# The product from 64 to 1024 in split float32r

### Which function is being tuned?

```python
def _L0_ffn_ref(x, U1, V1, b1, U2, V2, b2):     # x (4, 2048, 256), U1 (256, 64), V1 (64, 1024)
    P = jnp.einsum('bsd,dr->bsr', x, U1)        # 256 -> 64
    H = jax.nn.gelu(jnp.einsum('bsr,rf->bsf', P, V1) + b1, approximate=True)   # 64 -> 1024
    Q = jnp.einsum('bsf,fr->bsr', H, U2)        # 1024 -> 64
    return jnp.einsum('bsr,rd->bsd', Q, V2) + b2

x = _layernorm(x + _L0_attn_ref(x, ...))
x = _layernorm(x + _L0_ffn_ref(x, ...))
```

### What was edited?

V1 is split once, on VectorE ahead of the last stage, into a high part rounded to float32r and the rest. `low1` is no longer one tile of two halves but two tiles of 512 columns: `low1_parts` has the high part in partitions 0 to 63 and the low part in 64 to 127, and `low1_again` has the high part again in partitions 64 to 127. ScalarE makes the high parts with four copies of 64x256 in place of one of 128x256, and VectorE makes the low part with two subtractions of 64x256 (`lower_parts`), which stand behind the statistics of the residual sums. Each f is now one float32r product of 512 columns over 128 rows (both parts of `low1` times the high part of V1), and one over 64 rows (the high part of `low1` times the low part of V1), the latter in pairs of an even and an odd f in the two halves of the rows. To make room `res`, `o` and `low2` lie in the memory that the attention probabilities had. The diff without the declarations of tiles and semaphores, of which `low1_parts` and `low1_again` are [128, 512], `v1_high` and `v1_low` [128, 1024]:

```diff
...
@@ -956,6 +959,8 @@
 
         for t in range(RT):
             nc.vector.bn_stats(stats[which][:, t, :], src[:, t, :]).then_inc(stat_made[which], 1)
+        if which == 1 and n + 1 <= LAST:
+            lower_parts(dve, n + 1)
         dve.wait_ge(stat_made[which], (n + 1) * RT)
         for t in range(RT):
             last = nc.vector.bn_aggr(mean_var[which][:, t, :], stats[which][:, t, :])
@@ -1043,7 +1048,23 @@
         project(pe, n, 0)
         project(pe, n, 1)
 
+    def split_v1(dve):
+
+        dve.wait_ge(constants_in, 16 * CONSTANTS)
+        nc.vector.tensor_copy(exact(v1_high[:, :]), v1_sb[:, :]).then_inc(v1_split, 1)
+        dve.wait_ge(v1_split, 1)
+        nc.vector.tensor_tensor(exact(v1_low[:, :]), v1_sb[:, :], v1_high[:, :], ALU.subtract).then_inc(v1_split, 1)
+
+    def lower_parts(dve, n):
+
+        for i, part, rows in halves:
+            high = (low1_parts, low1_again)[i]
+            dve.wait_ge(low1_copied, 4 * n + 2 * (i + 1))
+            nc.vector.tensor_tensor(exact(low1_parts[RANK:2 * RANK, rows]), low1_ps[part, 0:HN], high[part, rows],
+                                    ALU.subtract).then_inc(low1_lowered, 1)
+
     def start_rows(dve):
+        split_v1(dve)
         nc.vector.memset(minus_half[:, :], -0.5).then_inc(const_set, 1)
         nc.vector.memset(eps[:, :], EPS).then_inc(const_set, 1)
         dve.wait_ge(sums_in, 16)
@@ -1102,25 +1123,30 @@
                 def lower(n):
                     pe.wait_ge(yT_copied, n + 1)
                     if n > 0:
-                        pe.wait_ge(low1_copied, n)
+                        pe.wait_ge(low1_copied, 4 * n)
+                        pe.wait_ge(low1_lowered, 2 * n)
                     for c in range(KC):
                         for i, part, rows in halves:
                             last = nc.tensor.matmul(low1_ps[part, 0:HN], u1_sb[:, c, :], yT[:, c, rows],
                                                     start=(c == 0), stop=(c == KC - 1))
                     last.then_inc(low1_made, 1)
 
-                def widen(n, f):
-                    if f % 2 == 0:
+                def widen(n, group):
+
+                    for f in group:
                         if f >= 4:
 
-                            pe.wait_ge(gelu_done, n * FB + f - 2)
+                            pe.wait_ge(gelu_done, n * FB + f - 3)
                         elif n > 0:
-                            pe.wait_ge(gelu_done, n * FB - 2 + f)
-                    for i, part, rows in halves:
-                        last = nc.tensor.matmul(h_ps[f // 2 % 2][:, i, f % 2 * HN:(f % 2 + 1) * HN],
-                                                v1_sb[part, f * P:(f + 1) * P], low1[part, :], start=True, stop=True)
-                    if f % 2:
-                        last.then_inc(h_made, 1)
+                            pe.wait_ge(gelu_done, n * FB + f - 3)
+                        nc.tensor.matmul(h_ps[f // 2 % 2][:, f % 2, :], exact(v1_high[:, f * P:(f + 1) * P]),
+                                         exact(low1_parts[:, :]), start=True, stop=False)
+                    for f in group:
+                        part, high = halves[f % 2][1], (low1_parts, low1_again)[f % 2]
+                        last = nc.tensor.matmul(h_ps[f // 2 % 2][:, f % 2, :], exact(v1_low[part, f * P:(f + 1) * P]),
+                                                exact(high[part, :]), start=False, stop=True)
+                        if f % 2:
+                            last.then_inc(h_made, 1)
 
                 def narrow(n):
                     if n > 0:
@@ -1150,13 +1176,14 @@
                     lower(n)
                     if n + 2 <= LAST:
                         project(pe, n + 2, 0)
-                    pe.wait_ge(low1_copied, n + 1)
-                    for f in range(FB // 2):
-                        widen(n, f)
+                    if n == 0:
+                        pe.wait_ge(v1_split, 2)
+                    pe.wait_ge(low1_copied, 4 * (n + 1))
+                    pe.wait_ge(low1_lowered, 2 * (n + 1))
+                    widen(n, range(FB // 2))
                     if n + 2 <= LAST:
                         project(pe, n + 2, 1)
-                    for f in range(FB // 2, FB):
-                        widen(n, f)
+                    widen(n, range(FB // 2, FB))
                     narrow(n)
                     if n + 1 <= LAST:
                         turn(pe, n + 1)
@@ -1169,15 +1196,16 @@
                     act.wait_ge(low1_made, n + 1)
                     if n > 0:
                         act.wait_ge(h_made, n * FP)
-                    nc.scalar.copy(low1[:, :], low1_ps[:, 0:HN]).then_inc(low1_copied, 1)
+                    for i, part, rows in halves:
+                        for copy, high in zip(halves, (low1_parts, low1_again)):
+                            nc.scalar.copy(exact(high[copy[1], rows]), low1_ps[part, 0:HN]).then_inc(low1_copied, 1)
                     if n > 0:
 
                         act.wait_ge(low2_made, n)
                     for f in range(FB):
                         if f % 2 == 0:
                             act.wait_ge(h_made, n * FP + f // 2 + 1)
-                        nc.scalar.activation(hT[:, f, :].rearrange("p (i n) -> p i n", i=2),
-                                             h_ps[f // 2 % 2][:, :, f % 2 * HN:(f % 2 + 1) * HN], ACT.Gelu_apprx_tanh,
+                        nc.scalar.activation(hT[:, f, :], h_ps[f // 2 % 2][:, f % 2, :], ACT.Gelu_apprx_tanh,
                                              bias=b1_col[:, f:f + 1]).then_inc(gelu_done, 1)
                     act.wait_ge(low2_made, n + 1)
                     if n > 0:
@@ -1188,6 +1216,7 @@
 
             @block.vector
             def _(dve):
+                lower_parts(dve, 0)
                 for n in range(LAST + 2):
                     if n > 0:
                         add_ffn(dve, n - 1)
```

More of the change, by code:

```diff
@@ L823, in project_and_feed_forward @@
     v1_sb = sb("v1", [2 * RANK, FF])
+    v1_high, v1_low = sb("v1_high", [2 * RANK, FF]), sb("v1_low", [2 * RANK, FF])
     u2_sb = sb("u2", [P, FB, RANK])
@@ L837, in project_and_feed_forward @@
     y_b2 = two(sb, "y_b2", [P, RT, D])
-    res = sb("res", [P, RT, D])
-    o_sb = two(sb, "o", [P, RT, D])
+    res = h_room[:, 2, 0:RT * D].rearrange("p (t d) -> p t d", d=D)
+    o_sb = [h_room[:, 2 + i, (1 - i) * RT * D:(2 - i) * RT * D].rearrange("p (t d) -> p t d", d=D) for i in range(2)]
     stats = two(sb, "stats", [P, RT, 6])
@@ L844, in project_and_feed_forward @@
     yT = sb("yT", [P, KC, N])
-    low1 = sb("low1", [2 * RANK, HN])
+    low1_parts, low1_again = sb("low1_parts", [2 * RANK, N]), sb("low1_again", [2 * RANK, N])
     hT = h_room[:, 0:2, :].rearrange("p a (f n) -> p (a f) n", n=N)
-    low2 = sb("low2", [2 * RANK, HN])
+    low2 = h_room[:, 3, RT * D:RT * D + HN]
     rows_ps = pairs[0]
@@ L872, in project_and_feed_forward @@
     low1_made = sem("low1_made")
+    v1_split = sem("v1_split")
     low1_copied = sem("low1_copied")
+    low1_lowered = sem("low1_lowered")
     h_made = sem("h_made")
```

### Where does the old version spend its time?

One profiled execution on the slowest core, in us unless ns is written; L12 is line 12 of the kernel. 1 busy time (PEld: TensorE's weight loads), 2 busy tenths in 40 slices (PEclk: granted clock), 3 DMA queues, 4 the chain that ended last, 5 costly groups with the idle time before them and its releaser, 6 DMA issues. The chain is left out here.

```text
span 2832.3 us, 65636 instructions
## 1 busy us (share of the span) xinstructions
PE 2786.7 (98%) x27008; PEld 1306.1 (46%) x27008; DVE 2610.8 (92%) x2728; ACT 2423.4 (86%) x4467; POOL 530.5 (19%) x559
## 2 busy tenths in 40 slices
PE   9898999999999999999999999999999999999998
PEld 7663444444444444444444444444444444445665
DVE  3478999999999999999999999999999999993886
ACT  4347999999999999999999999999999999996444
POOL 2101111111111111111111111111111111103553
PEclk9999999999999999999999999999999999999999
DMA  6655333333333333333323333333333333324551
GB/s 201 210 170 146 94 101 101 99 93 93 95 96 97 99 97 97 101 101 99 93 91 94 97 98 100 95 99 101 101 98 94 94 93 96 94 61 148 146 149 45
DMA packets 216877, 302.81 MB, mean 107 GB/s; under 512 B 33216, under 2 KB 158656, under 8 KB 210144
## 3 DMA queue, kind: packets, MB, share of 16 engines
q1 hardware_dynamic: 216576, 298.61, 34.5%
HBM read 196.29 MB, written 102.76 MB: 106 GB/s over the span
## 5 line engine op out<-in xcount | busy, mean ns | idle before, releaser
L711 DVE TENSOR_REDUCE b_chunk_max<-pair 128x1 f32<-128x1024 f32 x2048 | 2363.4, 1217 | 22.4 <-PE pair L576 13.7
L673 ACT ACTIVATE b_probs<-pair 128x512 f32<-128x512 f32 x4096 | 2217.1, 595 | 155.6 <-PE pair L593 39.1
L606 PE MATMUL pair<-b_probs,b_v 128*32 128x256 f32 x16384 | 1309.6, 391 | 5.1
L593 PE MATMUL pair<-b_q,b_k 54*128 54x512 f32 x4096 | 1258.6, 538 | 0.2 <-ACT b_probs L673 0.2
L576 PE MATMUL pair<-b_k,b_q 54*128 54x512 bf16 x4096 | 797.5, 387 | 19.3 <-DVE b_chunk_max L711 11.0
L593 PEld LDWEIGHTS pair<-b_q,b_k 54*128 54x128 f32 x4096 | 666.3, 190 | 26.7 <-issue 9.9
L576 PEld LDWEIGHTS pair<-b_k,b_q 54*128 54x128 bf16 x4096 | 195.7, 92 | 855.0 <-issue 826.0
L606 PEld LDWEIGHTS pair<-b_probs,b_v 128*32 128x32 f32 x16384 | 324.4, 108 | 518.5 <-issue 274.6
L768 POOL TENSOR_TENSOR b_v<-b_v_room,b_zeros 128x256 f32<-128x256 f32 x64 | 47.0, 734 | 1844.6 <-DMA b_v_room<-v_rows 1758.9
L1179 ACT ACTIVATE b_probs<-pair,c_b_col 128x512 f32<-128x512 f32 x128 | 77.6, 689 | 58.7 <-PE pair L1120 58.5
L753 POOL TENSOR_TENSOR b_coarse<-b_row,b_zeros 128x512 bf16<-128x512 f32 x64 | 81.8, 1279 | 80.0 <-DMA b_row<-rows 42.1
(11 more groups left out here) (65 smaller groups left out, 1004.9 us busy)
## 6 DMA issues: line engine op xcount, KB each, us to landing
fine_parts<-b_fine SPq DMA_DIRECT2D x64, 512.0 KB, 12.4
b_k<-fine_parts SPq DMA_DIRECT2D x128, 256.0 KB
rows<-a_full SPq DMA_DIRECT2D x64, 256.0 KB
b_row<-rows SPq DMA_DIRECT2D x64, 256.0 KB, 11.5
coarse_parts<-b_coarse SPq DMA_DIRECT2D x64, 256.0 KB, 8.3
b_q<-coarse_parts SPq DMA_DIRECT2D x128, 128.0 KB
b_k<-coarse_parts SPq DMA_DIRECT2D x128, 128.0 KB
b_q<-fine_parts SPq DMA_DIRECT2D x128, 128.0 KB
```

Source lines behind the costliest of these rows:

```text
L593: nc.tensor.matmul(banks[bank_of[head, b]], exact(k2[par][a:a + R2, t * P:(t + 1) * P]), exact(q2[par][a:a + R2, j // 2 * N:(j // 2 + 1) * ...
L606: last = nc.tensor.matmul(banks[out_bank[head]][32 * j:32 * j + VW, half * VH:(half + 1) * VH], v2[head % 2][:, t * VW:(t + 1) * VW], prob ...
L673: nc.scalar.activation(probs[:, t % PR, j * N:(j + 1) * N], banks[bank_of[head, b]], ACT.Exp).then_inc(block_read, 1)
L711: nc.vector.tensor_reduce(chunk_max[head % 2][:, c:c + 1], scores1[c % 2][:, :], AX.X, ALU.max).then_inc(chunk_read, 1)
```

### How fast was the old version?

| | before |
|---|---|
| median of 3 runs | 2832.88 us (2831.96 to 2833.45) |
| profiled execution, its own time | 2834.05 us |
| its span | 2832.3 us |
| mean granted TensorE clock | 0.995 |
| TensorE busy | 2786.7 us (98%) |
| VectorE busy | 2610.8 us (92%) |
| ScalarE busy | 2423.4 us (86%) |
| GpSimd busy | 530.5 us (19%) |
| one block of the last stage, 2640.0 to 2654.5 us | TensorE busy 14.46, VectorE 11.70, ScalarE 6.61, GpSimd 8.20 us |

### What was expected?

TensorE was taken to set the last stage's pace. The terms -4 - 1.0 + 3.2 gave -1.8 us; since the 0.7 us wait might be 0.8 to 0.9, the forecast was 2831.8 us, no change, between 2822 and 2843 us.

### What happened to the run time?

Change in run time: +0.64%.

The changed kernel takes 2852.67 us in the median (2847.32 to 2853.0, 4 runs) where the kernel before takes 2832.65 us: a ratio of 1.0064, with a 95% interval of 1.0051 to 1.0076. It is 20 us slower. The profiled execution took 2853.0 us, its span is 2851.2 us and its mean granted clock 0.993.

The account below looks back on a forecast made before the run.

Parts of the forecast that it names:

- 4 us gained in thirteen blocks: Last stage, thirteen blocks: each gains 0.3 us, from 1.0 us saved by the product against a 0.7 us wait.
- 1.0 us gained in the first: First block of the last stage: its subtractions wait for no residual sums, so it keeps the whole saving of 1.0 us.
- 3.2 us lost in the last two: Last two blocks: no projection hides the chain; about 2 us more wait less 0.4 us saving, 1.6 us lost twice.
- nothing for the split of V1: VectorE before the last stage: the split, some 4 us, falls into idle time and costs nothing.
- a gain of 1.0 us a block: Widening product on TensorE: a half block costs 0.93 + 0.50 = 1.43 us instead of 1.93 us, if 64-row pairs overlap.
- the forecast's way to slower: Widening product: 64-row float32r pairs do not overlap, a block saves only 0.1 us, kernel near 2844 us; slower had chance 0.28.
- the product wait 0.7 us in each block: Ahead of the widening product: VectorE's low part is ready at about 2700.9, where the product had started at 2700.23.
- Its own terms, 2697.38 + 1.29 + 1.40 + 0.70: VectorE in one block: start of residual sums, 1.29 us and 1.40 us of work, then two subtractions of 0.35 us each.
- the 0.4 us that the products were to give back there: Last two blocks: 0.4 us of the product's saving remains, since ScalarE sets the rest.

### Why the kernel became slower, and what the forecast missed

The forecast was 2831.8 us, no change, from 2822 to 2843 us; the measured 2852.67 us lies 20 us above the kernel before (2832.65 us). The main cause is the new chain on VectorE ahead of the widening product: TensorE's product waits until residual sums, statistics and then two subtractions are through. In the steady blocks this costs 1.08 us each, by estimate 14 us over thirteen blocks. With the subtractions made for the first block only, and all products and copies kept, the kernel took 2837.61 us beside 2839.46 us for the kernel before, a ratio of 0.9994 (0.9979 to 1.0008), where the changed kernel had been at 1.0064 and 1.0066; in the traces the last stage went from 250.4 us back to 239.2 us (237.3 before). That kernel is not faster than the one before either, though its steady blocks are 0.68 us shorter: in its one trace, of an execution of 2845.55 us, the last two blocks and the end took 45.8 us for 35.5, with four copies ahead of the product and the granted clock at half.

The forecast's sum was 4 us gained in thirteen blocks, 1.0 us gained in the first, 3.2 us lost in the last two and nothing for the split of V1. In the trace the thirteen blocks lost 5.9 us, the first gained 0.1 us, the last two with the end lost 7.3 us, and the last stage began 5.8 us later.

**The product gains less.** The forecast put a half block at 1.43 us instead of 1.93 us, a gain of 1.0 us a block, with 0.25 us for a pair of 64-row float32r products. Without the wait a half block measures 1.59 us: four products over 128 rows take 0.93 us, as forecast, and two pairs take 0.66 us, so 0.33 us each. The gain is 0.67 us a block. The pairs do overlap; the forecast's way to slower, that they do not, did not come true. With the pairs left out a block was 1.54 us shorter, 0.34 to 0.43 us a pair.

**The chain costs more.** The forecast had the product wait 0.7 us in each block, with two subtractions of 0.35 us behind sums and statistics. (Its own terms, 2697.38 + 1.29 + 1.40 + 0.70, give 2700.8 and not 2700.9, so 0.5 to 0.6 us.) The subtractions took 0.45 us each from start to start, the product began 0.52 us after the second one, and TensorE waited 0.82 us. The products behind a wait then need 0.23 us more until the next thing can start, which the forecast left out. So the chain costs 1.08 us a block (14.92 us with it, 13.84 us without). With that, the sign of the block is turned: forecast 0.3 us gained, measured 0.4 us lost. That there is a gain and a chain against it was right; both terms were mis-sized, 0.33 us too much gain and 0.38 us too little for the chain. Putting the subtractions ahead of the statistics made the wait 0.22 us and a block 14.32 us, and the kernel 9.8 us faster than the changed one on the same chip, which shows that VectorE's order sets the wait; the four copies on ScalarE end earlier. One of the thirteen blocks, the third of the stage, lost 1.2 us: there the residual sum stands behind a reciprocal on VectorE and TensorE waited 1.26 us for it (before 0.59 us).

**The first block.** Its subtractions wait for no sums, and the forecast let it gain the full 1.0 us. It took 14.40 us for 14.52: TensorE still waited 0.32 us for the second subtraction, which stands behind the copies.

**The tail.** The forecast took 1.6 us for each of the last two blocks, 3.2 us in all; it was 7.3 us, 2.7 us in the last but one and 4.6 us in the last. The wait itself was near the forecast: 2.3 us longer in each (2.73 us for 0.44 us), where 2 us was forecast. But the 0.4 us that the products were to give back there became 0.5 us lost (5.32 us from the first product to `narrow` for 4.85), as the low products of f = 4 to 7 stand behind the high product of f = 7, which waits for the gelu of f = 3: the second gelu group starts 3.44 us behind the first, in the middle of which ScalarE has nothing to do for 1.0 us. And the clock, of which the forecast said nothing, fell to 0.50, 1.2 GHz, in the last block, for the 6.6 us looked at from 2830.4 us on. With products put into the waits, which do nothing but keep TensorE busy, the clock stayed at 1.00 and the tail took 41.0 us instead of 42.8 to 44.6. So of the tail's loss 5.5 us are waits and order, and 1.8 to 3.6 us the clock. The Trainium skill, page "TensorE: Matmul & The Clock Gate", section "What's actually happening", has this as the rule that the throttled state is the default one and activity releases it; the traces agree, with 1.00 throughout while the waits were filled and 0.50 after at least one of them was not.

**The split of V1.** The forecast called it free, since VectorE idles after it, and priced it at 4 us; it took 1.84 us. That idle time ends with loads that are issued only after the reciprocal behind the split, so the split pushes them back. In the trace of the changed kernel TensorE came to wait 3.86 us for the first sum of a projection with x and ran the next projection at a granted clock of 0.50 at first (6.55 us for 3.72 us), and the last stage began 5.8 us later. The split alone, with the tiles at their old places, did not do this: TensorE waited 0.41 us there, and it cost nothing measurable (1.0002, 0.9992 to 1.0013). With the split moved behind the statistics of the second block that wait was 0.67 us, and the ratio was 1.0040 (1.0027 to 1.0053), for 1.0064 and 1.0066, which would be some 7 us. With both the early split and the new places in the kernel before, the trace shows the late start, but the ratio was 1.0006 (0.9997 to 1.0016), at most 4.5 us. So the late start is in the traces, and its size in unprofiled runs, and its cause in the new places, are not settled.

### What carries over to other kernels?

An operand that takes more steps to make moves the product to the end of a chain: follow the whole chain from what starts it, on the engine that makes the operand, in the order of that engine's program, before counting what the product saves; here two subtractions of 0.45 us behind statistics that TensorE did not need cost 1.08 us a block and outweighed a gain of 0.67 us. Put such a step ahead of work that is not waited for, and look at the last iterations by themselves, where nothing fills the wait and the clock may fall as well. Before idle time on an engine is called slack, look at what ends it: here it ended with loads that hang on the engine's next instruction. The added split alone cost nothing measurable, but with the tiles moved as well the traces show the last stage starting later.

### What did the runs show of the hardware?

- Four float32r products of 512 columns over 128 rows took 0.93 us in a row, 0.23 us each; a pair of 64-row ones, which start within 10 ns of each other, took 0.33 us, although either has as many columns.
- The weight loads of the 64-row products took 184 ns each and those of the 128-row ones 189 ns. The Trainium skill, page "TensorE: Matmul & The Clock Gate", section "LDWEIGHTS (loading the stationary operand)", says that a load is paid by its columns and not by its rows; the trace agrees, both having 128 columns. That the two loads are what makes a pair dearer than one product is a guess that no run here tested.
- The granted clock fell to 0.50 in one trace after the second of two waits of 2.8 us and stayed at 1.00 after the first; in two other traces of the same tail it fell in both blocks, and in a kernel whose waits were 1.6 us it fell right behind the first of them. Which wait costs the clock could not be told from its length.
